# Causal attention: probabilities divided on POOL before they are turned, and values as the weights of the mixing

### What is the reference?

```python
q = jnp.einsum('bpm,imh->bpih', x, W_Q) + b_Q
k = jnp.einsum('bpm,imh->bpih', x, W_K) + b_K
v = jnp.einsum('bpm,imh->bpih', x, W_V) + b_V
scores = jnp.einsum('bpih,bqih->bipq', q, k) / attn_scale
causal = jnp.tril(jnp.ones((S, S), dtype=bool))
scores = jnp.where(causal, scores, jnp.float32(IGNORE))
attn = jax.nn.softmax(scores, axis=-1)
z = jnp.einsum('bpih,biqp->bqih', v, attn)
out = jnp.einsum('bqih,ihm->bqm', z, W_O) + b_O
```

### What was edited?

For the causal kind, VectorE inverts the row sums once the exponentials of a pair are done, and POOL multiplies the probabilities by them, in place, before they are turned. The mixing takes both heads of a pair together: values are the weights, turned probabilities the moving operand, and the result is already turned. ScalarE copies it out of PSUM. The division, the turning of the output and VectorE's copy of it fall away in this kind. The turned probabilities get four buffers for three. Masks are added to the diagonal blocks only, and the scores are computed by blocks of 128 columns.

```diff
@@ TensorE: scores of a pair
+                        def block(j, q, k, at, start, stop):
+                            return pe.matmul(sc[:, j, at:at + P], head_q(2 * u + j, q),
+                                             head_k(2 * u + j, slice(k * P, (k + 1) * P)), start=start, stop=stop)
+
+                        diagonal = mask[:, 0:columns].rearrange("p (b k) -> p b k", k=P)[:, 0:3:2, :]
                         for j in range(2):
-                            pe.matmul(sc[:, j, 0:columns], net.ident16[:, :], mask[:, 0:columns],
-                                      start=True, stop=False)
-                        for q, a, b, at in segs:
...
+                            block(j, 1, 0, P, True, True)
+                        for j in range(2):
+                            pe.matmul(sc[:, j, 0:columns].rearrange("p (b k) -> p b k", k=P)[:, 0:3:2, :],
+                                      net.ident16[:, :], diagonal, start=True, stop=False)
+                        for j in range(2):
+                            block(j, 0, 0, 0, False, False)
+                        for j in range(2):
+                            block(j, 1, 1, 2 * P, False, True).then_inc(s.scores_ready, 1)
@@ TensorE: turning
-                        pe.wait_ge(s.probs_ready, h + 1)
+                        pe.wait_ge(s.shared if across else s.probs_ready, h + 1)
@@ TensorE: mixing
+                    def mix_pair(u):
+                        r, c = u // pairs, u % pairs
+                        pe.wait_ge(s.turned_read, 2 * u + 2)
+                        piece = 2 * (2 * c * dim // v_w) + 1
+                        pe.wait_ge(s.side_read, uses["v", r * pairs + piece])
+                        if u >= 2:
+                            pe.wait_ge(s.out_copied, u - 1)
+                        for n, (q, k, _, _) in enumerate(blocks):
+                            for j in range(2):
+                                last = pe.matmul(op[64 * j:64 * j + 64, u % 2, q * P:(q + 1) * P],
+                                                 v_sb[:, r % 2, k, (2 * c + j) * dim:(2 * c + j + 1) * dim],
+                                                 turned[:, (2 * u + j) % deep, n * P:(n + 1) * P],
+                                                 start=(k == 0), stop=(k == q))
+                        last.then_inc(s.mixed, 1)
@@ TensorE: order of a step
                                     turn(h - 2)
-                                if 0 <= h - 3 < all_heads:
+                                if across and lot_at(h, 0) is not None:
+                                    mix_pair(lot_at(h, 0))
+                                if not across and 0 <= h - 3 < all_heads:
                                     mix(h - 3)
-                                if lot_at(h, 1) is not None:
+                                if not across and lot_at(h, 1) is not None:
                                     turn_out(lot_at(h, 1))
@@ ScalarE
+                    def copy_pair(u):
...
+                        act.wait_ge(s.mixed, u + 1)
...
+                        act.activation(o_t[:, r % 2, c, 0:LEN], op[:, u % 2, 0:LEN], ACT.Copy)\
+                           .then_inc(s.out_copied, 1)
...
+                            if across and 0 <= h <= last_step and lot_at(h, 0) is not None:
+                                copy_pair(lot_at(h, 0))
@@ POOL
+                    for h in range(all_heads if across else 0):
+                        pool.wait_ge(s.inverted, h // 2 + 1)
+                        for n, (q, a, b, at) in enumerate(segs):
+                            last = pool.tensor_scalar(probs[:, h % 3, at:at + b - a], probs[:, h % 3, at:at + b - a],
+                                                      sums[:, h, n:n + 1], None, ALU.mult)
+                        last.then_inc(s.shared, 1)
@@ VectorE: order of a step
                                     copy_turned(h - 2)
-                                if lot_at(h, 0) is not None:
+                                if not across and lot_at(h, 0) is not None:
                                     scale_out(lot_at(h, 0))
-                                if lot_at(h, 1) is not None:
+                                if not across and lot_at(h, 1) is not None:
                                     copy_out(lot_at(h, 1))
+                                if across and j == 1 and h < all_heads:
+                                    dve.wait_ge(s.probs_ready, h + 1)
+                                    dve.reciprocal(sums[:, h - 1:h + 1, :], sums[:, h - 1:h + 1, :])\
+                                       .then_inc(s.inverted, 1)
```

More of the change, by code:

```diff
@@ L656, in attention @@
     rotary = kind == "local"
+    across = kind == "causal"
     heads = {"bucket": A_HEADS, "window": A_HEADS, "local": F_HEADS, "causal": D_HEADS}[kind]
@@ L689, in attention @@
         "extra_ready", "raw_ready", "sq_ready", "raw_split", "sq_split", "cos_ready", "sum_ready",
-        "norm_ready", "vec_steps", "act_steps", "cleared"])
+        "norm_ready", "vec_steps", "act_steps", "cleared", "inverted", "shared"])
     clears = 2 if near else 0
@@ L741, in attention @@
         probs = net.sbuf("t_probs", [P, 3, columns], ctx=ctx)
-        turned = net.sbuf("t_turned", [P, 3, 384], ctx=ctx)
+        deep = 4 if across else 3
+        turned = net.sbuf("t_turned", [P, deep, 384], ctx=ctx)
         neg_max = net.sbuf("t_negmax", [P, all_heads, 2], ctx=ctx)
@@ L864, in mix @@
                                 last = pe.matmul(op[0:rows, g % 2, q * P + j * dim:q * P + (j + 1) * dim],
-                                                 turned[:, h % 3, n * rows:(n + 1) * rows],
+                                                 turned[:, h % deep, n * rows:(n + 1) * rows],
                                                  values[:, hr * dim:(hr + 1) * dim],
                                                  start=(n == mine[0][0]), stop=(n == mine[-1][0]))
+                        last.then_inc(s.mixed, 1)
[12 more added lines that the diff above has]
+                                                 start=(k == 0), stop=(k == q))
                         last.then_inc(s.mixed, 1)
@@ L924, in _ @@
                     nc.scalar.preload_act_table_set("natural_log_exp_and_others")
+                    def copy_pair(u):
+                        r, c = u // pairs, u % pairs
+                        act.wait_ge(s.mixed, u + 1)
+                        if c == 0 and r >= 2:
+                            act.wait_ge(s.side_ready, uses["out", r - 2])
+                        act.activation(o_t[:, r % 2, c, 0:LEN], op[:, u % 2, 0:LEN], ACT.Copy)\
+                           .then_inc(s.out_copied, 1)
                     for t in range(turns):
@@ L1032, in read_v @@
                         if r >= 2:
-                            dve.wait_ge(s.mixed, (r - 1) * heads)
+                            dve.wait_ge(s.mixed, (r - 1) * (pairs if across else heads))
                         outs = [(v_sb[:, r % 2, n % 2, cut], 0)]
@@ L1057, in copy_turned @@
                         dve.wait_ge(s.turned, h + 1)
-                        if h >= 3:
-                            dve.wait_ge(s.mixed, h - 2)
-                        last = dve.tensor_copy(turned[:, h % 3, 0:whole * rows], tp[:, h % 2, 0:whole * rows])
+                        if h >= deep:
+                            dve.wait_ge(s.mixed, (h - 4) // 2 + 1 if across else h - 2)
+                        last = dve.tensor_copy(turned[:, h % deep, 0:whole * rows], tp[:, h % 2, 0:whole * rows])
                         for n, (_, _, first, _) in enumerate(blocks[whole:], whole):
-                            last = dve.tensor_copy(turned[0:P - first, h % 3, n * rows:(n + 1) * rows],
+                            last = dve.tensor_copy(turned[0:P - first, h % deep, n * rows:(n + 1) * rows],
                                                    tp[0:P - first, h % 2, n * rows:(n + 1) * rows])
```

### Where does the old version spend its time?

How to read it: one execution, slowest core, us unless ns; L and a number is a source line. 1 busy time by engine, 2 the same in 40 slices (tenths; PEclk the granted TensorE clock), 3 DMA queues, 4 the chain that set the end, 5 groups by cost and what they waited for, 6 DMA issues and landing times. The chain is left out here.

```text
span 3149.6 us, 51043 instructions
## 1 busy us (share of the span) xinstructions
PE 2711.7 (86%) x17952; PEld 1889.3 (60%) x17952; DVE 1946.7 (62%) x3459; ACT 1607.9 (51%) x3670; POOL 1109.0 (35%) x881
## 2 busy tenths in 40 slices
PE   7988997997677776999898799799499899995899
PEld 4755664665233334888566566568377677774677
DVE  4654554655568775666555465567566577776565
ACT  4456565665444443555665566555355533332555
POOL 1223223322145433777322322244077400000576
PEclk9989998998798887999999899899699999997899
DMA  5000000000000000010100000000144000000442
GB/s 212 2 1 1 1 1 1 1 1 1 0 0 0 0 0 28 28 41 14 63 1 2 1 2 1 1 1 2 42 121 121 14 1 1 1 1 1 122 120 68
DMA packets 10418, 80.62 MB, mean 26 GB/s; under 512 B 1688, under 2 KB 1688, under 8 KB 2840
## 3 DMA queue, kind: packets, MB, share of 16 engines
q1 hardware_dynamic: 10176, 77.46, 7.6%
HBM read 76.07 MB, written 1.38 MB: 25 GB/s over the span
## 5 line engine op out<-in xcount | busy, mean ns | idle before, releaser
L476 POOL TENSOR_TENSOR e_hr<-e_hidden,e_hh 128x512 fp32r<-128x512 f32 x392 | 506.3, 1294 | 275.9 <-ACT e_hh L434 275.6
L1438 POOL TENSOR_TENSOR l_turnedby<-l_turnedby,l_straight 128x512 f32<-128x512 f32 x128 | 200.3, 1565 | 563.8 <-DVE l_turnedby L1485 563.8
L948 ACT ACTIVATE t_probs<-t_sc,t_negmax 65x256 f32<-65x256 f32 (+2 forms) x384 | 164.6, 436 | 316.1 <-DVE t_negmax L1047 315.0
L498 DVE TENSOR_TENSOR e_acted<-e_gate,spread 128x512 f32<-128x512 f32 x304 | 210.2, 692 | 184.6 <-ACT e_gate L450 174.8
L450 ACT ACTIVATE e_gate<-e_gate 128x512 f32<-128x512 f32 x304 | 176.9, 582 | 271.0 <-PE e_gate L385 270.9
L507 DVE TENSOR_TENSOR e_hidden<-e_acted,e_up 128x512 f32<-128x512 f32 x328 | 225.6, 688 | 75.3 <-PE e_up L385 39.3
L468 POOL TENSOR_TENSOR e_wr<-w_experts,e_wh 128x384 fp32r<-128x384 f32 (+1 forms) x66 | 80.3, 1216 | 535.4 <-ACT e_wh L428 535.4
L434 ACT ACTIVATE e_hh<-e_hidden 128x512 fp32r<-128x512 f32 x392 | 244.6, 624 | 8.8 <-DVE e_hidden L507 6.1
L1478 DVE TENSOR_TENSOR l_straight<-l_proj,l_cos 128x512 f32<-128x512 f32 x128 | 88.5, 692 | 241.5 <-ACT l_sq L1394 241.5
L1948 POOL TENSOR_TENSOR m_hc<-m_state,m_c 128x1024 f32<-128x1024 f32 x64 | 151.4, 2366 | 230.2 <-DVE m_state L2015 174.3
L383 PE MATMUL e_gate<-e_xh,e_wh 128*128 128x512 f32 x392 | 163.9, 418 | 72.7 <-DVE e_xr L485 51.6
(11 more groups left out here) (283 smaller groups left out, 6739.2 us busy)
## 6 DMA issues: line engine op xcount, KB each, us to landing
spread<-share_dram SPq DMA_DIRECT2D x24, 1024.0 KB, 4.6
spread<-share_dram SPq DMA_DIRECT2D x8, 896.0 KB, 5.3
w_experts<-w_e_dram SPq DMA_DIRECT2D x1, 6144.0 KB, 36.9
spread<-share_dram SPq DMA_DIRECT2D x8, 768.0 KB, 5.5
spread<-share_dram SPq DMA_DIRECT2D x8, 640.0 KB, 5.8
w_experts<-w_h_dram SPq DMA_DIRECT2D x1, 4800.0 KB, 13.9
spread<-share_dram SPq DMA_DIRECT2D x8, 512.0 KB, 5.9
w_f<-w_f_dram SPq DMA_DIRECT2D x1, 3213.0 KB, 16.5
```

The source lines that it names most:

```text
L476: pool.tensor_tensor(hid_rest[:, n % 3, :], hidden[:, n % 2, :], hid_high[:, n % 3, :].bitcast(F32), ALU.subtract).then_inc(s.hidden_rest, 1)
L498: dve.tensor_tensor(acted[:, n % 2, :], gate_ps[:, n % 2, :], cut(spread[:, i % 2, :], g), ALU.mult).then_inc(s.weighted, 1)
L948: last = act.activation(probs[0:rows, h % 3, at:at + w], sc[0:rows, h % 2, at:at + w], ACT.Exp, bias=neg_max[0:rows, h, n:n + 1], accum_ou ...
L1438: pool.tensor_tensor(turned_by[:, u % 2, :], turned_by[:, u % 2, :], straight[:, u % 2, :], ALU.add)\
```

### How long did it take before?

| | |
|---|---|
| time, median of 3 runs (lowest to highest) | 3150.59 us (3140.97 to 3151.38) |
| the profiled execution's time, and its span | 3151.39 us, 3149.6 us |
| busy in the span: TensorE, VectorE, ScalarE, POOL | 86%, 62%, 51%, 35% |
| granted TensorE clock, mean (1 is full speed) | 0.934 |
| mixing matmuls (line 864), from 2600 to 2900 us | 78.9 us |
| copies of turned probabilities (line 1060), same stretch | 52.0 us |

### What happened to the run time?

New time over old: 0.993, so faster.

The changed kernel takes 3126.34 us (median of 4 runs, 3122.86 to 3131.20), the kernel before 3150.99 in the same comparison: ratio 0.993, 95% interval 0.9906 to 0.9954. It is faster, by 24.7 us, where 45 were forecast: the time lies inside the forecast range, the gain is little more than half of the forecast. The profiled execution took 3125.17 us, its span is 3123.4.

What follows compares the result with a forecast made beforehand. TensorE was taken to set the causal stage's pace, busy for 325 of 340 us. A gain of 0.7 us a pair over 64 pairs gave 45 us, hence 3106 us, range 3080 to 3138.

Steps and rivals of the forecast that it cites:

- The turn without values falls to a cycle of 4.2 to 4.5 us: Causal stage, from 4.85 us: mask to last sum, 3.75 us, plus ScalarE's copy between the exponentials, some 0.45 us.
- POOL's multiplies take 1 us a head and fit behind the next scores: Causal stage: estimated from 636 ns for 256 columns of two inputs; 2 us a pair, hidden behind the next scores.
- 0.7 us a pair, times 64: Causal stage: net gain counted for each pair of heads; 64 pairs give 45 us.
- Smaller masks save 0.1 us a pair: TensorE's scores in the causal stage: masks shrink by a third, taking 0.1 us off a turn.
- Turns with values come to about 4.8, held by VectorE: Causal turns that also project values: about 4.8 us, held by VectorE's reciprocal and value read.
- TensorE's mixing in 0.64 to 1.28 us: Twelve 128-column matmuls a pair: 1.28 us one after another, 0.64 if the heads' array halves overlap; before, 0.62 and 0.72.
- The stronger rival: POOL's multiply takes 2.6 us a head, its loop over 6 us; kernel ends near 3180 us; slower given 0.10.

### Why was the prediction right in direction, and its gain nearly twice the measured one?

The kernel became faster, 3126.3 us for 3151.0, because TensorE has less to do. It shows most plainly in turns (one turn handles a pair of heads) that also project values: mixing both heads with the values as weights takes 0.81 us where the two mixings took 0.62 and 0.71; the turning of the output, 0.23, and a wait of 0.27 are gone; two of every four such turns went from 5.71 to 4.88 us. That TensorE fills these two was tested on one: with the scores computed as in the kernel before, 0.21 us less work for TensorE, it fell by just 0.21, to 4.67. The other fell to 4.81 only, as TensorE then waited for POOL in it.

The gain stayed near half of the forecast mainly because of POOL, which makes TensorE wait. With POOL's multiplies left out the kernel took 3111.7 us against 3126.3, and the causal stage 331.8 us against 348.2: of the 24 us that the stage fell short of the forecast (20.8 gained, 45 foreseen) 16.4 go with the multiplies. Some 8.9 of them lie in the turns; the other 7.5 lie at the stage's end, about 3.5 in the longer chain through POOL and an estimated 4.0 in a lower granted clock behind it. The end's share is the less certain one: with VectorE's reciprocal moved ahead of a copy and POOL's work unchanged, the end was 2.9 us shorter, all of it a shorter stretch of the lower clock. Point by point:

- *The turn without values falls to a cycle of 4.2 to 4.5 us.* It did, to 4.45 (four of them 4.02, 4.82, 4.45 and 4.45), at the upper edge, but by luck. The cycle named, from scores through the exponentials with ScalarE's copy between, exists but is 4.29 us long: it showed once the multiplies were out. What held the turn was the longer loop of reciprocal, POOL, turning, mixing, copy, exponential, which the prediction saw only as the way to a slower kernel.
- *POOL's multiplies take 1 us a head and fit behind the next scores.* This is the step that failed: the overlap first, the size with it. They take 1.53 us a head, and TensorE waits for them at both turnings of most turns without values, and at the end of the stage. The estimate took 636 ns for 256 columns of two inputs in proportion, 0.95 us for a head's 384 columns. But a head is two instructions, 605 ns for 128 columns and 925 for 256, which is 2.5 ns a column and some 0.285 us an instruction that the estimate left at nothing; twice 0.285 is the 0.57 that it lacked. Moving ScalarE's copy behind both exponentials cut one loop and gave 0.09 us a turn; moving the reciprocal ahead of VectorE's copy cut the other and left every turn as it was; with both moves eight turns took 40.63 us, as without multiplies (40.68; 41.70 in the changed kernel), and the kernel took 3116.1 us. So what the multiplies cost in the turns is due to their place in two loops of nearly one length, and not to POOL being full: it is busy for 191 of the stage's 348 us. Whether they would still cost something behind both moves was not tried; every other turn without values still waits for them.
- *0.7 us a pair, times 64.* The multiplication took every pair for a common one. Of each eight, the turn with the output projection went from 8.68 to 8.89 us: what had covered the wait for VectorE's addition was part of what the change removed. With the projection issued earlier it took 8.40. And the end of the stage, where no scores cover POOL, grew from 32.5 to 37.1 us: TensorE idles 2.4 us there and then runs at a lower granted clock (0.59), the last output projection taking 6.01 us for 3.72. Without multiplies the end took 29.6 us, and the projection 3.72. The clock fell behind this wait in all five profiles in which it lasted 2.3 to 2.4 us, and in neither of the other two, where it was 1.98 us (both moves) or missing (no multiplies). That the wait is the reason was not tested by itself.
- *Smaller masks save 0.1 us a pair.* They cost: the scores as changed, with more and shorter matmuls and the mask between them, take 0.21 us more of TensorE. Undoing this shortened the stage by 6.1 us, 0.72 of them in every eight turns.
- *Turns with values come to about 4.8, held by VectorE.* The size was right for two of four (4.88), the reason wrong: TensorE holds these. The first of the four, 5.31 us, waits for POOL: with both moves it took 4.88 too.
- *TensorE's mixing in 0.64 to 1.28 us.* Measured 0.81, near the lower end, which reads as the two heads' halves of the array overlapping in good part; no run keeps the halves apart. The Trainium skill, TensorE: Matmul & The Clock Gate, Part 3 (Packing small matmuls), has matmuls in different column groups run concurrently; the trace agrees as far as it goes, with 0.81 us for twelve matmuls that would take an estimated 1.28 in a row.

The stronger rival, a loop through POOL of over 6 us at 2.6 us a head, named the right loop; at 1.53 us a head it was 4.45 us long, and so cost part of the gain and not all of it.

### What carries over to other kernels?

When work moves to an idle engine, price not its load but the loop that it enters: follow one buffer round through every engine, in each engine's own order, back to where it began. Two loops of nearly one length hide each other, and a cut of either shows little until both are cut. A gain per repetition holds for the repetitions that look like the one it was read from; those with extra work, and the end, where nothing covers a longer chain, are counted by themselves.

### What did the runs show of the hardware?

POOL's multiply of 128 partitions by a scalar of each took 605 ns for 128 columns and 925 for 256, while a two-input operation on 256 columns took 636 ns in the same program. The difference of the two forms, 320 ns for 128 columns, is 2.5 ns a column; on that line some 285 ns are left for an instruction of any width. The two-input operation took 636 ns for 256 columns, and 942 and 1014 for 384 in two groups of rows: 2.4 to 3 ns a column, with hardly a fixed part. The rows are of different stages, outputs and types, so what makes the fixed part was not isolated. The Trainium skill, GPSIMD Engine Reference, section 3.1, gives about 2.6 cycles an element for two inputs as a limit of reading and 1.8 for a tight loop; by these figures an operation with one tensor input should not be the dearer of the two. Here it was, and the measurement decides.

Twelve records of 128-column score matmuls on half of the array's rows, with a mask of 256 columns a head between them, took TensorE 0.21 us a pair more than four of 128 and four of 256 behind a mask of 384, though they moved fewer mask columns. Which of the differences costs it was not isolated.

At the end of the stage TensorE waited 2.3 to 2.4 us for POOL in five profiles. In each the granted clock fell to its lower level, 1.2 GHz, at the end of the wait or soon behind it, and the same 16 records of the output projection took 3.72, 4.74, 5.48, 5.49 and 6.01 us, by how many of them fell into it.
